# One-hots read from PSUM, a histogram by row fetches, longer slots, and a sort spread between sums, in a four-layer graph network

## The edit

Five things are changed. (1) The one-hots of a batch are laid out column by column, their counting operand (0 to 127) is read from PSUM in fp32, and the digits are int32 in SBUF instead of bf16; one batch follows each slot instead of two. (2) The counts at `dst`, which is sorted, are no longer made by one-hots: a sample of every 625th edge tells in which row of 625 edges a node ends, GpSimd fetches these 98 x 128 rows during sort B, and ScalarE counts with a sign and an accumulated sum how many edges lie at or below the node. Of the 388 batches 192 remain. (3) Slots are longer: 25 tiles instead of 5 in `edges_2`, where the last slot goes by parts of 5, and 16 instead of 8 in `edges_3`. (4) The loads of the edges' attributes are issued by ScalarE instead of SyncE, in `edges_01` and `edges_3`. (5) Sort A's minima and maxima are each put between two pairs of tiles' sums, where before they stood in a row behind the slot. Step counters are cleared each turn in place of a moving base.

```diff
-PER_SLOT = 4.3
+RING = 7
+FINE_AT = 50
+ROWS_AT = 58
+PER_PAIR = 1.08
-SL = 5
+SL2 = 25
+PART2 = 5
-SL3 = 8
+SL3 = 16
...
+    def parts(self, v, s, i):          # compare(), with a yield behind each instruction but the last
         if kind == "plain":
             s.done(v.tensor_tensor(low, lo, hi, ALU.min))
+            yield
             last = v.tensor_tensor(high, lo, hi, ALU.max)
...
# VectorE, edges_01
-            def slot(c, q):
+            def slot(c, q, between=None):
...
+                    if between is not None and t % 2:
+                        between()
...
-                        sortA.compare(v, s, i)
-                        yield 2.45, None
+                        for _ in sortA.parts(v, s, i):
+                            yield 1.22, None
+                        yield 1.22, None
...
+                s.done(v.tensor_copy(k.ps[:, 6, 0:P], count[:, :]))
+                s.done(v.tensor_scalar(digits[:, 0], k.src_i[:, LEFT:T], 7, None, ALU.logical_shift_right))
+                s.done(v.tensor_scalar(digits[:, 1], k.src_i[:, LEFT:T], P - 1, None, ALU.bitwise_and))
...
-                v.tensor_tensor(h[:, 0:NB], count_hi[:, :, :], over(digits[:, d, at], 1, NB), ALU.is_equal)
-                v.tensor_tensor(h[:, NB:], count_lo[:, :, :], over(digits[:, d + 1, at], 1, P),
+                v.tensor_tensor(h[:, :, 0:NB], over(k.ps[:, 6, 0:NB], 1, HB), over(digits[:, 0, at], 2, NB), ALU.is_equal)
+                v.tensor_tensor(h[:, :, NB:], over(k.ps[:, 6, 0:P], 1, HB), over(digits[:, 1, at], 2, P),
                                 ALU.is_equal).then_inc(hot_ready, 1)
...
                 for q in range(NQ):
                     slot(c, q)
-                    for i in range(2 * q, min(2 * q + 2, per)):
-                        batch(c, a, per, i, first, columns)
+                    batch(c, a, q, first)
...
# GpSimd, edges_01
+            def fetch_row(i):
+                if i >= RING:
+                    pool.wait_ge(fined, i - RING + 1)
+                gather(pool, ring[i % RING], ins["dst"].rearrange("(r c) -> r c", c=SC), row_i[:, i:i + 1], row_got[i % RING])
+
+            pool.wait_ge(rows_ready, 1)
+            for i in range(ROWS_AT):
+                fetch_row(i)
...
# ScalarE, edges_01
+            def fine(i):
+                act.wait_ge(row_got[i % RING], 16 * (i // RING + 1))
+                if i >= 2:
+                    act.wait_ge(fined, i - 1)
+                act.activation(junk[:, i % 2, :], ring[i % RING], ACT.Sign, scale=-1.0, bias=limit[:, i:i + 1],
+                               accum_out=found[:, i:i + 1]).then_inc(fined, 1)
...
+            for i in range(FINE_AT):
+                fine(i)
             for e in range(2 * LGP):
                 sortB.fetch(act, e)
...
+            def load(c, q):
+                at = bass.ds(LEFT + c * CHUNK + q * SG, SG)
+                act.dma_start(v64[:, q], e64[:, at, :]).then_inc(loaded[q], 16)
+                act.dma_start(v16[:, q], e16[:, at, :]).then_inc(loaded[q], 16)
```

More of the change, by code:

```diff
@@ L35 @@
 HB = 16
+HPER = 4
 ZQ = 8
-DG = -(-T // HB) * HB
-CONSTS = 16
-PER_SLOT = 4.3
+SR, SC = 640, 625
+RING = 7
+FINE_AT = 50
+FINE_TURN = 8
+ROWS_AT = 58
+CONSTS = 18
+PER_PAIR = 1.08
 LEFT_AT = 30
@@ L43 @@
 CH = SL * NS
-CHUNKS = T // CH
-SL3 = 8
+SL2 = 25
+NS2 = 5
+CH2 = SL2 * NS2
+CHUNKS2 = T // CH2
+PART2 = 5
+SL3 = 16
 NS3 = 4
@@ L79, in link, with fresh @@
         self.wait(self.done(ins))
+    def fresh(self):
+        self.wait(self.n)
+        self.eng.sem_clear(self.sem)
+        self.base = self.n = 0
 def is_first(c):
@@ L198, in compare @@
             s.link(last)
+    def compare(self, v, s, i):
+        for _ in self.parts(v, s, i):
+            pass
     def flip(self, pe, e):
@@ L232, in edges_01 @@
         sameB, sameA = sb("sameB", [P, CB], BF16), sb("sameA", [P, CA], BF16)
-        digits = sb("digits", [P, 4, DG], BF16)
-        count_hi, count_lo = sb("count_hi", [P, NB, HB], BF16), sb("count_lo", [P, P, HB], BF16)
-        hot = sb("hot", [P, 2, NB + P, HB], BF16)
+        digits = sb("digits", [P, 2, CB + CA], I32)
+        count = sb("count", [P, P], I32)
+        hot = sb("hot", [P, 2, HB, NB + P], BF16)
+        some5, digit5 = sb("some5", [P, SR // P], I32), sb("digit5", [P, 2, SR // P], I32)
+        cum5 = sb("cum5", [NB, P])
+        row_f, row_i = sb("row_f", [P, NB]), sb("row_i", [P, NB], I32)
+        limit_i, limit, found = sb("limit_i", [P, NB], I32), sb("limit", [P, NB]), sb("found", [P, NB])
         v64, v16 = sb("v64", [P, NQ, SG, D]), sb("v16", [P, NQ, SG, A16])
@@ L259, in edges_01 @@
         spareA = Xf[:, 2 * CA:3 * CA].bitcast(I32)
-        digits_i = [Xf[:, h * DG:h * DG + T].bitcast(I32) for h in range(2)]
+        junk = bufsA[1][:, CB:2 * CB].bitcast(BF16)[:, 0:2 * SC].rearrange("p (a c) -> p a c", a=2)
         codesB, codesA = bufsA[1][:, 0:CB].bitcast(I32), bufsA[0].bitcast(I32)
@@ L264, in edges_01 @@
         lv16 = dflat[:, LEFT * D:LEFT * R1W].rearrange("p (t f) -> p t f", f=A16)
-        hflat = hot[:, :, :, :].rearrange("p a b t -> p (a b t)").bitcast(F32)
+        hotf = hot[:, :, :, :].rearrange("p a t b -> p (a t b)")
+        hflat = hotf.bitcast(F32)
         mates = hflat[:, 0:2 * SG * P].rearrange("p (a t i) -> p a t i", a=2, t=SG)
-        lo_i = hflat[:, 0:P * HB].bitcast(I32)
-        hi_i = hflat[:, P * HB:(P + NB) * HB].bitcast(I32)
+        hot5 = hotf[:, 4 * SG * P:4 * SG * P + (SR // P) * (NB + P)].rearrange("p (t b) -> p t b", b=NB + P)
+        ring = [run80[:, :, :, :].rearrange("p q t f -> p (q t f)")[:, r * SC:(r + 1) * SC].bitcast(I32) for r in range(4)] + \
+               [runS[:, :, :, :].rearrange("p q t f -> p (q t f)")[:, r * SC:(r + 1) * SC].bitcast(I32) for r in range(3)]
         ends_i = hflat[0:NB, 0:4 * P].bitcast(I32).rearrange("h (a l) -> h a l", a=4)
@@ L325, in sort_B, with sample_digits, sample_rows @@
                         sortB.compare(v, s, i)
+                        if i == 1:
+                            sample_digits()
+                        if i == 7:
+                            sample_rows()
                         if i == LEFT_AT:
                             left_prepare()
+            def sample_digits():
+                v.wait_ge(l_some, 16)
+                v.wait_ge(consts, 4)
+                s.done(v.tensor_scalar(digit5[:, 0], some5[:, :], 7, None, ALU.logical_shift_right))
+                s.link(v.tensor_scalar(digit5[:, 1], some5[:, :], P - 1, None, ALU.bitwise_and))
+                v.tensor_tensor(hot5[:, :, 0:NB], over(count[:, 0:NB], 1, SR // P), over(digit5[:, 0], 2, NB),
+                                ALU.is_equal).then_inc(hot5_ready, 1)
+                v.tensor_tensor(hot5[:, :, NB:], over(count[:, :], 1, SR // P), over(digit5[:, 1], 2, P),
+                                ALU.is_ge).then_inc(hot5_ready, 1)
+                v.tensor_scalar(limit[:, :], limit_i[:, :], 0.5, None, ALU.add).then_inc(limit_ready, 1)
+            def sample_rows():
+                v.wait_ge(counted5, 1)
+                s.link(v.tensor_scalar(row_f[:, :], k.ps[:, 3, 0:NB], -1.0, 0.0, ALU.add, ALU.max))
+                v.tensor_copy(row_i[:, :], row_f[:, :]).then_inc(rows_ready, 1)
             def left_prepare():
@@ L432, in slot @@
                 v.wait_ge(got[q], 16 * SG * (c + 1))
-                if not is_first(c):
-                    v.wait_ge(storedS[q], 16 * c)
                 if q or not is_first(c):
                     v.wait_ge(scanned, n)
-                base = s.n
+                done80 = doneS = 0
                 for t in range(SG):
@@ L518, in _, with between @@
                 for q in range(NQ):
[L519 to L527, removed]
+                    def between():
+                        nonlocal over_by
+                        over_by -= PER_PAIR
+                        while over_by < 0:
+                            cost, task = next(work, (None, None))
+                            if cost is None:
+                                break
+                            over_by += cost
+                            if task:
+                                task_slots.setdefault(NQ * c + q, []).append(task)
+                    slot(c, q, between)
             assert next(work, None) is None
@@ L530, in _, with batch @@
             s.link(v.tensor_copy(k.tails[1][:, :], runS[:, NQ - 1, SG - 1, :]))
-            def batch(c, a, per, i, first, columns):
-                n = first + per * (c - a) + i
-                if not (isinstance(c, int) and first == 0 and c == a and i < 2):
+            def batch(c, a, i, first):
+                n = first + HPER * (c - a) + i
+                if first or not is_first(c - a) or i >= 2:
                     v.wait_ge(counted, n if i == 0 else n - 1)
-                at = bass.ds(columns + HB * (per * (c - a) + i), HB)
-                d = 2 if first else 0
+                at = bass.ds(HB * n, HB)
@@ L559, in _ @@
+                s.fresh()
+            s.fresh()
```

(193 more changed lines are left out.)

172 lines of the change are left out of this document (74 added, 98 removed).

## The computation

```python
# layer 0: edge_attr_64 summed at both ends of each edge
agg = zeros.at[src].add(edge_attr_64); agg = agg.at[dst].add(edge_attr_64)
x = layernorm(x + mlp0(concat[x, agg]))
# layer 1: mean of edge_attr_16 at dst
e_agg = segment_sum(edge_attr_16, dst) / maximum(cnt, 1.0)
x = layernorm(x + mlp1(concat[x, e_agg, u]))
# layer 2: a matrix for each of 16 edge types, sum at dst
out = segment_sum(x[src] @ weight[edge_type], dst)
x = layernorm(x + out)
# layer 3: an edge mlp, its mean and its maximum at dst
h = mlp(concat[x[src], x[dst], edge_attr_32])
o = mlp4(concat[x, segment_sum(h, dst) / maximum(cnt, 1.0), segment_max(h, dst), u])
return layernorm(x + o)
```

## Where the time went without the edit

| | |
|---|---|
| time before, median of 3 | 13880.75 us (13878.15 to 13884.07) |
| profiled execution | 13875.54 us, span 13873.8 us |
| POOL (GpSimd) busy | 10387.5 us, 75% of the span |
| DVE (VectorE) busy | 6233.8 us, 45% |
| PE (TensorE matmul) busy | 4370.7 us, 32% |
| ACT (ScalarE) busy | 1488.2 us, 11% |
| POOL busy, 0 to 250 us (first sort) | 88.8 us |
| DVE busy, 0 to 250 us | 210.1 us |
| POOL busy, 600 to 1500 us (second sort behind the slots) | 713.5 us, 614 instructions |
| POOL busy, 3000 to 4000 us (one-hots) | 818.1 us, 598 instructions |
| POOL busy, 7000 to 8000 us (`edges_2`) | 756.0 us, 801 instructions |
| POOL busy, 11000 to 12000 us (`edges_3`) | 755.9 us, 802 instructions |

### Profiler output for the unedited kernel

The page is one execution under the profiler, slowest core; times in us unless marked ns, Lnnn a source line. Parts: engine busy times, 40 slices in busy tenths (PEclk is TensorE's granted clock), DMA queues, the critical chain, the costliest instruction groups (busy, mean ns, idle before and its releaser), DMA issues. The chain is left out here.

```text
span 13873.8 us, 113727 instructions
## 1 busy us (share of the span) xinstructions
PE 4370.7 (32%) x16060; PEld 3452.2 (25%) x16060; DVE 6233.8 (45%) x22012; ACT 1488.2 (11%) x5273; POOL 10387.5 (75%) x10001
## 2 busy tenths in 40 slices
PE   2000035555555117000000000002555555555556
PEld 1000034545555114000000000001334444444333
DVE  8666445555555435222222222222555555555554
ACT  0011100000000115000000000000111111111111
POOL 4777768888888776777777777777777777777774
PEclk6555555555555558555555555555555555555555
DMA  3333333333333435222222222221222222222221
GB/s 76 99 102 101 106 85 89 91 90 90 86 88 86 110 100 171 65 66 65 66 65 66 65 67 65 66 66 39 65 66 65 66 66 66 65 66 66 65 66 36
DMA packets 878710, 1071.91 MB, mean 77 GB/s; under 512 B 255803, under 2 KB 541464, under 8 KB 877735
## 3 DMA queue, kind: packets, MB, share of 16 engines
q1 hardware_dynamic: 553526, 795.62, 17.6%
q0 software_dynamic: 325104, 275.46, 12.0%
HBM read 517.28 MB, written 552.93 MB: 77 GB/s over the span
## 5 line engine op out<-in xcount | busy, mean ns | idle before, releaser
L116 POOL DMA_INDIRECT g<-in_edge_attr,idxs x3072 | 3795.7, 1236 | 1006.8 <-issue 859.1
L116 POOL DMA_INDIRECT msg<-Y,idx x3125 | 2950.1, 944 | 1018.4 <-issue 941.0
L116 POOL DMA_INDIRECT yg<-ytab,idx x3125 | 2949.7, 944 | 962.7 <-issue 900.6
L1319 DVE SCALAR_TENSOR_TENSOR run<-run,same,msg 128x64 f32<-128x64 f32 x3125 | 891.7, 285 | 3014.7 <-DMA msg<-Y,idx 2925.1
L799 PE MATMUL ps<-hot 128*98 128x128 bf16 x6208 | 1524.0, 420 | 1517.6 <-DVE hot L540 1517.6
L443 DVE SCALAR_TENSOR_TENSOR run<-run,sameD 128x80 f32<-128x80 f32 x3072 | 906.8, 295 | 2195.1 <-issue 1388.3
L799 PEld LDWEIGHTS ps<-hot 128*98 128x98 bf16 x6208 | 1444.4, 260 | 1597.4 <-DVE hot L540 1597.3
L1711 DVE SCALAR_TENSOR_TENSOR run<-run,same,ps 128x32 f32<-128x32 f32 x3125 | 774.7, 248 | 1546.1 <-PE ps L1616 1450.1
L931 PE MATMUL ps<-tail,before 128*128 128x64 f32 (+2 forms) x10 | 2.8, 422 | 4398.3 <-PEq L1245 3916.6
L931 PEld LDWEIGHTS ps<-tail,before 128*128 128x128 f32 x10 | 2.4, 321 | 4398.9 <-issue 4398.9
L1597 PE MATMUL ps<-eaT,W1e 128*128 128x256 f32 (+1 forms) x784 | 469.2, 702 | 1309.1 <-DMA yg<-ytab,idx 1308.5
(11 more groups left out here) (300 smaller groups left out, 6569.3 us busy)
## 6 DMA issues: line engine op xcount, KB each, us to landing
R<-run SPq DMA_DIRECT2D x390, 320.0 KB, 2.3
R<-run SPq DMA_DIRECT2D x626, 160.0 KB, 1.8
R<-run SPq DMA_DIRECT2D x390, 256.0 KB, 2.1
v<-in_edge_attr SPq DMA_DIRECT2D x384, 256.0 KB, 3.2
RA<-runS SPq DMA_DIRECT2D x256, 256.0 KB, 2.8
Y<-tab SPq DMA_DIRECT2D x98, 512.0 KB
msg<-Y,idx POOLq DMA_INDIRECT x3125, 2.5
Z<-zeros SPq DMA_DIRECT2D x125, 400.0 KB, 2.8
```

What stands on the lines that cost most here:

```text
L116: eng.indirect_dma_start(out=out, out_offset=None, in_=table, in_offset=bass.IndirectOffsetOnAxis(ap=index, axis=0)).then_inc(sem, 16)
L1319: ins_ = v.scalar_tensor_tensor(out=run[:, q, t, :], in0=prev, scalar=same[:, q, t:t + 1], in1=msg[:, q, t, :], op0=ALU.mult, op1=ALU.add)
```

## On the chip

New time over old: 0.9588, so faster.

| | before | after |
|---|---|---|
| median, 8 runs each on one chip | 13879.1 us | 13308.37 us |
| ratio, 95% interval | | 0.9588 [0.9578, 0.9599] |
| span of the profiled execution | 13873.8 us | 13307.2 us |
| POOL busy | 10387.5 us | 9906.6 us |
| DVE busy | 6233.8 us | 6152.9 us |

What follows compares the result with a forecast made beforehand. GpSimd's gathers, issued one after another, were taken to set the time of the three edge stages. Terms -680 + 70 + 35 - 15 = -590 us gave 13290 us, range 13170 to 13420.

Steps and rivals of the forecast that it cites:

- Its 680 us: Gathers in the stretch with one-hots: 1664 at 1354 - 944 ns excess each; all but nothing should remain, booked -680 us.
- the prediction's way to no gain: PSUM one-hots still hold GpSimd in each of 192 slots, about 3.3 us each or 630 us; near 13920 us.
- The longer one-hots: One-hots reading PSUM: 3616 elements take an estimated 4.3 us, which with 3.3 us of sums fits the slot's 10 us.
- The spread of the second sort: Second sort's minima and maxima set apart between tiles' sums: looks harmful, booked +70 us.
- the phase: Second sort: a gather let in tries again 1.25 us later, inside the next minimum or maximum, and loses 0.8 us.
- the prediction's own product: Second sort: about 342 gathers losing 0.8 us, 275 us instead of 155.
- The cut from 120 to 70: Second sort's spread: 275 us instead of 155 was booked as only +70, as the phase may differ.
- Fetching 98 rows during the first sort: Row fetches during the first sort, where GpSimd gets in badly: booked +35 us.
- The longer slots: Longer slots: gathers have no waits at slot bounds to lose; -10 to -15, less a longer end drain, together -15 us.

## Review

### Why the prediction was right, and where its parts were off

**What made the kernel faster.** GpSimd issues gathers (indirect DMAs of 128 rows each) one after another, and they set the time. Before the change one gather in each slot of eight was held and lasted 4.17 us in the mean instead of 0.94, because it started while VectorE made two batches of one-hots (tables of comparisons, from which TensorE makes counts) from two SBUF operands. After the change the one-hots read one operand from PSUM, and the gathers that start in them take 0.94 us. Over the gathers 896 to 2688 of layer 0's edges, where the one-hots lie, that makes 656 us less, against 566.6 us less in all. The forecast was 680 us less there and 590 us in all (13290 us against the measured 13308.37). Its 680 us were 1664 gathers at 0.41 us; the trace of before has 684.5 us of such excess in this stretch. The step holds: with the counts read from SBUF again and all else as changed, the one-hots kept their 1.78 and 2.28 us, a gather took 4.18 us, and the kernel took 13934.74 us, slower than before the change. That is how the prediction's way to no gain would have looked, one held gather in each of 192 slots, which it put at 13920 us.

The Trainium skill, page "SBUF — State Buffer", section "Who interferes with whom", says that a VectorE instruction with two SBUF inputs contends with a GpSimd instruction that reads SBUF, and that one with at most one SBUF input, outside its two-port modes, does not. The trace agrees: 4.18 us with two such inputs, 0.94 us with one.

**What the prediction credited wrongly inside that sum.** It gave all 680 us to PSUM. The change also halves the number of batches, from 388 to 192, one behind a slot instead of two, since the counts at `dst` come from fetched rows. With the 192 batches in the old bf16 form from SBUF, and the other changes kept, the stretch took 386 us less than before, and the kernel 13586.14 us, 0.9813 of the time before. So the larger part of the gain in the stretch can be had without PSUM; PSUM is worth the 278 us from there to 13308.37, and 626 us where the one-hots have their new, longer form. What PSUM alone would give with all 388 batches was not run: two batches of 4.06 us and 3.3 us of sums are an estimated 11.4 us, more than the 10 us that the eight gathers of a slot take, so VectorE would then set the pace. The sum came out right because it booked the whole loss as gone, and the two parts together remove it.

**The longer one-hots fit.** Reading PSUM, a batch takes 4.06 us (forecast 4.3) where the old form took about 2.2; with the sums a slot still ends within the 10 us that eight gathers take, so VectorE does not become the limit. The Trainium skill, page "VectorE: DVE Perf Modes", section "The perf-mode tier table (the rule you actually need)", gives `tensor_tensor` of 2048 elements 1224 ns in bf16 from SBUF and 2293 ns at the plain rate in fp32 from SBUF, and names that plain rate for a PSUM operand too. The trace agrees: 1217 ns in the old form, 2279 ns from PSUM, and 2.28 us with the counts in fp32 from SBUF.

**The spread of the second sort was harmful, as forecast, and the size was in part luck.** It was booked at +70 us, and the first 896 gathers took 65.2 us longer. With the minima and maxima back in a row behind the slot the kernel took 13250.85 us, 57 us less than with the spread. The reason given was the phase: a gather let in when a minimum ends tries again 1.25 us later, while the next minimum starts after two tiles' sums, 0.82 us, and lasts 1.22 us. With one tile's sums between, the same gather arrives later in the next one, is held 0.30 us instead of 0.7 to 0.8, and the kernel took 13223.06 us, 85 us less than with two tiles' sums between. In a row, minimum and maximum hold one gather 1.8 us and mostly let the others by. But the prediction's own product, 342 gathers losing 0.8 us against 155 us in a row, gave 120 us; in the traces 303 gathers lose 0.72 us in the mean, 219 us, against 161 us in a row, which is 58 us. The cut from 120 to 70 had no row behind it.

**Two small terms were off.** Fetching 98 rows during the first sort was booked at +35 us and cost at most 9.8 (the first gather in sorted order starts at 279.3 us instead of 269.5). The step that failed was to count the fetches as added time: GpSimd's adds into the tables of the sort had waited 150 us for VectorE, and the fetches, 103.7 us of GpSimd's time, fill that wait. The groups of these adds, before and after:

```profile
L122 POOL DMA_INDIRECT table<-g,left_i x53 | 88.3, 1666 | 164.3 <-DVE left_i L353 150.1 <-issue 13.7 <-DMA table<-g,left_i 0.4
```

```profile
L136 POOL DMA_INDIRECT table<-g,left_i x53 | 88.7, 1674 | 19.4 <-issue 14.3 <-DMA table<-g,left_i 3.0 <-DVE left_i L405 1.5
```

The longer slots were booked at -15 us and cost about 22: the gathers of `edges_2` take 3919.8 us instead of 3902.7, the way from there to `edges_3` 1.9 us more, the gathers of `edges_3` 3903.9 instead of 3901.7, and the end 1.3 us more. In the four experiments, which keep the longer slots, the gathers of `edges_2` take 3916.6 to 3917.8 us. The step that failed was to see no loss in `edges_2`: its mean gather went from 944 to 950 ns. The lengths give a reason that no run isolated: before, 54 of 3125 gathers were longer than 955 ns, after it 519. From 6000 to 7000 us, 159 gathers start beside a sum before and take 945 ns in the mean, after it 191 do and take 967, against 944 with VectorE idle; so a gather now meets the sums more often, and at a worse place. Whether slots of 5 would bring the 17 us back was not tried.

What stays open is the change-over between the two sorted parts: GpSimd waits there once for 78.7 us, 67.7 us before. No run went into it, nor into having ScalarE issue the loads.

### What to carry to other kernels

Where GpSimd's gathers set the time, look at each long VectorE instruction that runs beside them: one with two SBUF operands holds the gather until it ends, 3.2 us for a batch of 4.06 us here, and a source in PSUM frees it even where the instruction is twice as long. Short ones matter little: the sums of 0.3 us read two SBUF operands as well, and from 2300 to 3400 us after the change the 257 gathers that start beside one take 978 ns in the mean, against 944 beside an idle VectorE. Do not put such instructions one by one between others without working out where the next gather arrives: spacing minima and maxima of 1.22 us at 2.04 us against a gather's 1.25 us cost 57 us, spacing them at 1.55 us won 85 us back. When a change has two parts that serve one end, try each alone before crediting either: half as many batches would have given the larger part of the gain in its stretch.

### What the hardware showed unexpectedly

A gather that is held is not let in between two long VectorE instructions when the second starts before the first has ended: with minimum and maximum of 1.22 us each, it lasted until both had ended.

```profile
1045.55 1.22 DVE L188 TENSOR_TENSOR X<-X 128x1024 f32<-128x1024 f32 x1
1045.96 2.75 POOL L130 DMA_INDIRECT g<-in_edge_attr,idxs  x1 [0.30 <-ACT idxs L919]
1046.68 1.22 DVE L190 TENSOR_TENSOR X<-X 128x1024 f32<-128x1024 f32 x1
1047.93 1.23 DVE L188 TENSOR_TENSOR X<-X 128x1024 f32<-128x1024 f32 x1
1049.02 0.95 POOL L130 DMA_INDIRECT g<-in_edge_attr,idxs  x1 [0.30 <-issue]
1049.08 1.22 DVE L190 TENSOR_TENSOR X<-X 128x1024 f32<-128x1024 f32 x1
```

These lines are of the run with minima and maxima back in a row. The maximum at 1046.68 starts 0.09 us before the minimum ends, and the gather at 1045.96 waits through both. The next minimum, at 1047.93, starts 0.03 us after that maximum has ended, and this is enough: the gather goes on, and ends 0.81 us after the maximum, 1.8 us late. The one at 1049.02, which starts 0.06 us before a maximum, is not held at all, and the maximum is not longer either. Why that one gets in was not tested; that it came first does not explain it, since in the changed kernel a gather that started 0.10 us before a minimum, with only sums ahead of that minimum, took 2.14 us. Two batches of one-hots in a row, each instruction starting some 0.08 us before the one ahead of it ends, held a gather through all four.

The new layout of the one-hots, with a column's digits side by side, also made TensorE faster: the 16 matmuls of a batch take 1.94 us after the change and 4.08 us in the run with 192 batches in the old form, both at a granted clock of 0.50, the lower of its two levels (1.2 GHz). It lies off the path: TensorE was 32% busy before and 20% after.
